# Reciprocal sums of two attention layers computed in 32 rows of each strip before they are copied to all partitions

**Profile.** The page is one execution under the profiler, slowest core; times in us unless marked ns, Lnnn a source line. Parts: engine busy times, 40 slices in busy tenths (PEclk is TensorE's granted clock), DMA queues, the critical chain, the costliest instruction groups (busy, mean ns, idle before and its releaser), DMA issues. The chain is left out here.

```text
span 6825.8 us, 83467 instructions
## 1 busy us (share of the span) xinstructions
PE 5862.3 (86%) x29330; PEld 2806.0 (41%) x29330; DVE 4732.5 (69%) x5813; ACT 4123.2 (60%) x5700; POOL 3447.9 (51%) x2742
## 2 busy tenths in 40 slices
PE   5788888898888888888888888888888888888885
PEld 2344444444444444444444444443444444444433
DVE  3677677677767777767777777777677777777662
ACT  2565566665566666566665566665566666566652
POOL 4354455554555554555554555554555554555433
PEclk7999999999999999999999999999999999999997
DMA  1121221211221212211222211222221222211210
GB/s 35 17 28 23 34 29 19 33 31 24 34 29 19 33 31 24 34 26 22 32 32 24 34 26 22 32 32 24 31 28 23 32 32 25 32 27 23 30 19 11
DMA packets 150720, 186.92 MB, mean 27 GB/s; under 512 B 45472, under 2 KB 113312, under 8 KB 150304
## 3 DMA queue, kind: packets, MB, share of 16 engines
q1 hardware_dynamic: 150304, 181.60, 19.8%
HBM read 17.93 MB, written 16.78 MB: 5 GB/s over the span
## 5 line engine op out<-in xcount | busy, mean ns | idle before, releaser
L1854 DVE TENSOR_REDUCE mx_half<-p_max 128x2 f32<-128x1024 f32 x2048 | 2498.7, 1220 | 612.1 <-PE p_max L2054 605.4
L1717 ACT ACTIVATE p<-p_head 128x1024 f32<-128x1024 f32 x2048 | 2092.4, 1022 | 1372.9 <-PE p_head L2054 1107.2
L1581 POOL TENSOR_TENSOR fsum<-fsum,fp 128x512 f32<-128x512 f32 x768 | 986.0, 1284 | 1275.2 <-ACT fp L1694 1274.9
L1560 POOL TENSOR_TENSOR fp_lo<-fp,fp_hi 128x512 fp32r<-128x512 f32 x1024 | 1320.1, 1291 | 360.8 <-ACT fp L1694 360.8
L2054 PE MATMUL p_max<-ks,qs 63*128 63x512 f32 x4096 | 1052.1, 510 | 515.7 <-DVE mx_half L1854 342.2
L1692 ACT ACTIVATE fp_hi<-fp 128x512 fp32r<-128x512 f32 x1024 | 644.8, 630 | 860.6 <-DVE fp L1908 635.1
L2054 PE MATMUL p_acc<-p,v 128*17 128x512 f32 x8192 | 1126.1, 628 | 0.1
L2054 PEld LDWEIGHTS p_max<-ks,qs 63*128 63x128 f32 x4096 | 401.1, 192 | 1534.1 <-DVE mx_half L1854 1086.7
L2054 PE MATMUL p_head<-qs,ks 64*128 64x512 f32 x4096 | 948.8, 459 | 32.8 <-ACT p L1717 8.8
L1694 ACT ACTIVATE fp<-fp 128x512 f32<-128x512 f32 x1024 | 631.8, 617 | 0.0
L2054 PEld LDWEIGHTS p_head<-qs,ks 64*128 64x128 f32 x4096 | 410.8, 197 | 517.1 <-ACT p L1717 360.8
(11 more groups left out here) (185 smaller groups left out, 8584.0 us busy)
## 6 DMA issues: line engine op xcount, KB each, us to landing
fsum<-f_rz SPq DMA_DIRECT2D x512, 64.0 KB, 6.3
qs<-cq_hi SPq DMA_DIRECT2D x128, 256.0 KB, 4.9
ks<-ck_hi SPq DMA_DIRECT2D x128, 256.0 KB, 5.0
x_in<-x_dram SPq DMA_DIRECT2D x32, 512.0 KB, 3.5
qs<-cq_lo SPq DMA_DIRECT2D x64, 256.0 KB, 5.4
ks<-ck_lo SPq DMA_DIRECT2D x64, 256.0 KB, 5.0
out_dram<-x SPq DMA_DIRECT2D x32, 512.0 KB, 2.7
o<-o SPq DMA_DIRECT2D x256, 32.0 KB, 1.9
```

The source lines that it names most:

```text
L1560: pool.tensor_tensor(fp_lo[u % 2][:, :], fp[u % 2][:, :], f32(fp_hi[u % 2][:, :]), ALU.subtract).then_inc(f.plo, 1)
L1581: pool.tensor_tensor(dst, dst, fp[u % 2][:, :], ALU.add).then_inc(f.sum, 1)
L1717: act.activation(p1[slot][:, 2 * pr:2 * pr + 2, :], P_HEAD[:, :].rearrange("p (e n) -> p e n", e=2), ACT.Exp, scale=float(DH) ** -0.5).the ...
L1854: dve.reduce_max(mx_half[:, pr, :, t, kh], P_MAX[:, :].rearrange("p (e n) -> p e n", e=2), AX.X)\
```

**Timings so far.**

- median time: 6817.65 us
- profiled execution: time, span: 6827.93 us, 6825.8 us
- TensorE busy: 5862.3 us, 86%
- VectorE busy: 4732.5 us, 69%
- ScalarE busy: 4123.2 us, 60%
- GpSimd busy: 3447.9 us, 51%
- dynamic DMA queue: 150304 packets, 181.60 MB, 19.8% of 16 engines
- mean granted TensorE clock: 0.931 of full speed

**Reference program.**

```python
# layer 0, and in the same manner layer 2; N = 1024, C = 128
attn = softmax(einsum('bnd,bmd->bnm', q, k) * C ** -0.5, axis=-1)
out = einsum('bnm,bmd->bnd', attn, v)
# layer 0: out = out @ Wp.T + bp, and the normed input is added
# layer 2: x + out
```

**Change tried.** The ones that `f_sums` loads are 32 columns wide in place of one, so that each strip of 32 partitions holds the same 128 sums in all of its rows. `f_recip` covers 128 partitions in place of 97. Each of the four DMAs reads 32 partitions, each row four times, in place of one partition 128 times; what it writes is unchanged, 128 rows of 512 bytes.

```diff
-        f_rz = sb("f_rz", [97, 2, C])
+        f_rz = sb("f_rz", [C, 2, C])
...
                 for j in range(4):
                     part = slice(h * HALF + j * C, h * HALF + (j + 1) * C)
-                    row = f_rz[32 * j:32 * j + 1, h, :].rearrange("a (x n) -> a x n", x=1)
-                    sp.dma_start(fsum[:, part], row.broadcast_to([1, C, C])).then_inc(f.row[h], 16)
+                    rows = f_rz[32 * j:32 * (j + 1), h, :].rearrange("r (x n) -> r x n", x=1)
+                    sp.dma_start(fsum[:, part], rows.broadcast_to([32, 4, C])).then_inc(f.row[h], 16)
...
-                dve.reciprocal(f_rz[:, h, :], P_CHAIN[0:97, 0:C]).then_inc(sem.chain, 1)
+                dve.reciprocal(f_rz[:, h, :], P_CHAIN[:, 0:C]).then_inc(sem.chain, 1)
...
                 for j in range(4):
                     part = slice(h * HALF + j * C, h * HALF + (j + 1) * C)
-                    last = mm(P_CHAIN[32 * j:32 * j + 1, 0:C], f32(ones_r[:, 0:1]), fsum[:, part])
+                    last = mm(P_CHAIN[32 * j:32 * (j + 1), 0:C], f32(ones_r[:, 0:32]), fsum[:, part])
```

**After the run.** The kernel now needs 10.9% less time.

| | before | after |
|---|---|---|
| median time | 6818.14 us (6817.07 to 6818.79, 4 runs) | 6071.11 us (6065.15 to 6085.48, 4 runs) |
| ratio | | 0.8908, 95% interval 0.8892 to 0.8923 |
| span of the profiled execution | 6825.8 us | 6070.5 us |
| TensorE busy | 5862.3 us, 86% | 5654.3 us, 93% |
| VectorE busy | 4732.5 us, 69% | 4776.8 us, 79% |

A forecast was written before the change was run, and what follows sets the result against it. No engine was taken as full; VectorE's division waiting for copied reciprocals held the kernel. 98 x 3.5 = 343 us, about 280 reaching the span, some 30 given back: likeliest 6570 us, 8 in 10 between 6450 and 6720.

The forecast's parts named there:

- the same partition: At the copies of reciprocals: all DMA engines reading one partition makes them slow, about 0.37 us of one engine per KB.
- the sum of the time saved: Over the division's waits: 343 us less waiting, about 280 us of it off the span, some 30 us given back.
- The landing of one copy: At the reciprocal copies: with 32 source partitions, landing falls from 6.3 us to about 2.3, near the 1.9 of `o`.
- Each of 98 waits: At VectorE's division: each wait for copied reciprocals shrinks by up to 4 us, taken as 3.5, 343 us in all.
- the issue of four: At the four reciprocal copies: issuing them takes 4.08 us, becomes the longer part and stays.
- 82% of a wait: At the division: TensorE lost 5.52 of 6.75 us of one wait, so about 280 of 343 us leave the span.
- Some 30 us: After the division's waits: this much of the saving is given back to waits that end next.
- The strongest way to the other side: At the copies: 512-byte packets cost the same from any partition, about 6825 us; chances: within 0.2% 0.07, slower 0.03.

**Why the prediction was wrong: the mechanism held, the sum left out two of three terms.**

The direction and, in the main, the mechanism were right. The kernel divides by softmax sums: a set of four DMAs, four sets per image, copies rows of reciprocals to all partitions, and VectorE waits for the last copy of a set before it multiplies by them ("the division"). The main cause of the 747 us is that each of these copies read a single partition, and such a copy is slow: it moved 26 GB/s, against 102 GB/s from 32 partitions. With the changed kernel's 32-row sums and reciprocals kept and only the copies' source put back to one row, the kernel took 6816.6 us, as long as before.

The prediction put the slowness down to all DMA engines reading "the same partition". That is too narrow: copies from four rows side by side moved 22 GB/s and took 7134.3 us, eight side by side 55 GB/s and 6392.17 us, four rows eight partitions apart 82 GB/s and 6097.51 us, 32 rows 6071.11 us. The rate rises with the number of groups of four adjacent partitions that a copy reads, not with the number of rows. The Trainium skill's page "SBUF — State Buffer" (section "Door 1: The DMA port swizzle") says that four adjacent partitions share a port and that DMA bandwidth depends on how many of the 16 ports are reached; the traces agree.

The step that failed is the sum of the time saved. It took one row of waits, those of the division, put it at 343 us, scaled it down to 280 and gave 30 back. The runs showed that row at 488 us with nothing to scale down, and two more terms with it that the sum put at nothing without a reason: 176 us of waits for another DMA on the same queue, and 145 us in which VectorE waited for TensorE. Point by point:

- The landing of one copy was to fall from 6.3 to about 2.3 us: right, 2.2 us.
- Each of 98 waits was to shrink by 3.5 us, 343 us in all: too small. The 6.3 us are of one copy from its own issue; a division waits for the last of four. From the first issue to the division it went from 10.45 to 4.08 us at the place read in both traces, and the issue of four, which was to stay at 4.08 us, fell to 2.53. The waits of the division fell from 515.8 to 27.5 us, 488 us in place of 343.
- 82% of a wait was to reach the span, since TensorE stood still for 82% of the one wait that was read: wrong way. With the copies' source put back to one row in three of the four sets of an image, 474.6 us of division waits came back and the kernel took 533 us longer, over 100%.
- A second wait was not in the sum. VectorE waited 205.1 us for softmax sums of layer 1 that a different DMA on the same queue gathers, and 28.9 us after the change. The prediction passes over that row of the list of waits. With the source put back to one row only in the set of copies that no division waits for, this wait returned to 206.3 us and the kernel took 237 us longer. The slow copies had held up the issue of what stands behind them on the queue: the gather left 14.96 us after the first copy, and 8.56 us with the fast ones.
- TensorE's clock was not in the sum. In four us behind a stall it was granted 0.50 of full speed in three of the four stalls read, 0.73 in the fourth, and VectorE then waited for TensorE's results. With the kernel before left as it was and TensorE kept busy in the stalls by 37 useless matmuls per image, both DMA waits stayed (514.3 and 206.2 us), the mean granted clock rose from 0.931 to 0.984, VectorE's waits for TensorE fell by 153.8 us, and the time fell by 162 us. With the change the same waits fell by 145 us and the clock rose to 0.981; that these 145 us are the clock's is argued from that likeness.
- Some 30 us were to go back to waits that end next. Such waits grew by about 10 us, and VectorE's busy time by 44.3 us, which the prediction did not name: near in size, for another reason.

The balance: 488 us of division waits, 176 us of waits for the gathered sums and 145 us of waits for TensorE make 809 us. Waits elsewhere took back about 10 and VectorE's longer instructions 44, which gives the 755 us by which the profiled span fell. The strongest way to the other side, a packet costing the same whatever partition it comes from, is refuted by four rows spread against four adjacent.

What stays open: why four adjacent rows give a lower rate than one, and whether the groups of four begin at multiples of four, as no source across such a boundary was tried.

**What to carry to other kernels.**

When a DMA copies a few rows to all partitions, let its source lie on partitions that are not side by side: four rows eight partitions apart came within 0.5% of 32 rows. If a matmul makes the row, a wider stationary operand makes the copies for next to nothing (1024 matmuls of 54.7 us in all, against 51.6, and their weight loads 20.7 us against 14.0). When a DMA becomes faster, look for its price in every wait for a DMA issued behind it on that queue, and not only in the wait for its own data. Look too at the clock after a stall that empties TensorE. Here the DMA waits alone fell short of what they cost: 187 us of them for 237 us of time, 475 us for 533.

**What the hardware showed that was not expected.**

- Reading more rows can be slower than reading one: four adjacent rows 7134.3 us, one row 6816.6 us.
- The copies of the kernel before, from partitions 0, 32, 64 and 96, moved 43 GB/s in one window in which the others of that set showed 24 to 26. The reason was not tried.
- In the kernel after, some divisions take longer. One of them runs where GpSimd works on two operands from memory:

```profile
3022.95 1.28 POOL L1560 TENSOR_TENSOR fp_lo<-fp,fp_hi 128x512 fp32r<-128x512 f32 x1
3023.28 1.50 DVE L1926 TENSOR_TENSOR f_num<-f_num,fsum 128x512 f32<-128x512 f32 x1
3024.19 1.71 POOL L1581 TENSOR_TENSOR fsum<-fsum,fp 128x512 f32<-128x512 f32 x1
```

In the kernel before a division took 0.69 us and a GpSimd addition into `fsum` 1.28. Here the division ends 0.55 us after the GpSimd instruction that began before it, and the next GpSimd instruction, which began beside the division, is stretched in turn. The 128 divisions took 88.2 us before and 114.6 after, 26 of the 44 us by which VectorE's busy time rose; how much of that comes from such meetings was not counted. The Trainium skill, page "SBUF — State Buffer", section "Who interferes with whom", puts an exclusive lock on the one pair of ports that VectorE and GpSimd share, and has a VectorE instruction with two inputs in SBUF contend there with a GpSimd instruction that reads SBUF. These rows roughly fit.
